# Second attention: routing of each group of rows one step sooner, scatter from step 9

## What was changed

Within the steps, a group's work for the experts moves: normalising from j = 2 to j = 1 (and behind the statistics of the tile's delta), transposes and logits from j = 3 to j = 2, the choice and the ranks from j = 0 of the next group to j = 3, the places and weights from j = 1 to j = 0. The rounds of the scatter begin at step 9, no longer 10; their order is the same. GpSimd's small power for the normalising (`deviation`) moves from behind a round to between its second and third transfer; for the last group it stays ahead of the round. `scatter` is split for this into `tails` and `send`.

```diff
--- before.py
+++ after.py
@@ -1113,6 +1113,10 @@
         nc.vector.tensor_copy(self.slots[:, (it * 2 + q) % self.RING, :], self.slots_f[:, :]).then_inc(self.slots_ready, 1)
 
     def scatter(self, pool, it, q, xn, k, turn, done):
+        self.tails(pool, it, q, xn, k, turn, done)
+        self.send(pool, it, q, xn, k, range(GT))
+
+    def tails(self, pool, it, q, xn, k, turn, done):
 
         m, nc = self.m, self.nc
         sent = 16 * GT
@@ -1125,7 +1129,10 @@
         nc.gpsimd.tensor_copy(xn[:, :, DEST].bitcast(I32), m.place[:, it * 2 + q, k, :])
         nc.gpsimd.tensor_copy(xn[:, :, WEIGHT], m.weight[:, it * 2 + q, k, :]).then_inc(self.tails_set, 1)
         pool.wait_ge(self.tails_set, turn + 1)
-        for j in range(GT):
+
+    def send(self, pool, it, q, xn, k, tiles):
+        m, slot = self.m, (it * 2 + q) % self.RING
+        for j in tiles:
             n = j * m.K + k
             pool.indirect_dma_start(m.rows_in, bass.IndirectOffsetOnAxis(ap=self.slots[:, slot, n:n + 1], axis=0),
                                     xn[:, j, :], None).then_inc(self.scattered[slot], 16)
@@ -1513,9 +1520,9 @@
     def keys_ready(eng, it, q):
         use_done(eng, bank_free, it, USES * (q - 1) + 6)
 
-    FIRST = 2 * GT + 2
+    FIRST = 2 * GT + 1
     in_order = [(q, k) for q in range(NG) for k in range(m.K)][:NT - FIRST]
-    rounds = in_order + [(NG - 3, 2), (NG - 2, 0), (NG - 3, 3), (NG - 2, 1), (NG - 1, 0), (NG - 2, 2), (NG - 1, 1),
+    rounds = in_order + [(NG - 2, 0), (NG - 3, 3), (NG - 2, 1), (NG - 1, 0), (NG - 2, 2), (NG - 1, 1),
                          (NG - 2, 3), (NG - 1, 2), (NG - 1, 3)]
 
     def run(eng, step):
@@ -1640,7 +1647,7 @@
                 scores(it, r + 1)
             if j == 0 and gexists(it, g + 1):
                 transposes(it, g + 1, xa, xa_ready, ((xt_ready, -1), (xft_ready, -3)), xa_t_made)
-            if j == 3 and gexists(it, g - 1):
+            if j == 2 and gexists(it, g - 1):
                 transposes(it, g - 1, xf[:, (g - 1) % XF, :, :], xf_ready,
                            ((xft_ready, -1),) + (((xt_ready, 2),) if gexists(it, g + 1) else ()), xf_t_made)
             if texists(it, r - 1):
@@ -1654,11 +1661,11 @@
                     outputs(it, r)
             if texists(it, r - 1):
                 projection(it, r - 1)
-            if j == 3 and gexists(it, g - 1):
+            if j == 2 and gexists(it, g - 1):
                 gdone(pe, xft_ready, it, g - 1)
                 rt.make_logits(pe, it, g - 1, xft, gdone)
-            if j == 0 and gexists(it, g - 2):
-                rt.make_ranks(pe, it, g - 2, gdone)
+            if j == 3 and gexists(it, g - 1):
+                rt.make_ranks(pe, it, g - 1, gdone)
 
 
         transposes(0, 0, xa, xa_ready, (), xa_t_made)
@@ -1751,8 +1758,8 @@
                     copy_keys(it, g + 1, f, u + 1 + f)
                 if f == 0 and texists(it, r + 1):
                     exponentials(it, r + 1)
-                if f == 0 and j == 0 and gexists(it, g - 2):
-                    rt.exponentials(act, it, g - 2, gdone)
+                if f == 0 and j == 3 and gexists(it, g - 1):
+                    rt.exponentials(act, it, g - 1, gdone)
                 if j == 1 and gexists(it, g + 1):
                     take_apart(it, g + 1, f, u + 1 + f, (0, 1))
                 if j == 2 and gexists(it, g + 1):
@@ -1845,8 +1852,8 @@
 
         def step(it, r):
             g, j = r // GT, r % GT
-            if j == 0 and gexists(it, g - 2):
-                rt.choose(dve, it, g - 2, gdone)
+            if j == 3 and gexists(it, g - 1):
+                rt.choose(dve, it, g - 1, gdone)
             if j == 3 and gexists(it, g + 2):
                 apply_a(it, g + 2)
             if texists(it, r + 1):
@@ -1854,7 +1861,7 @@
             if j == 2 and gexists(it, g + 2):
                 dve.wait_ge(added_by_pool, (g + 3) * GT - BY_DVE)
                 statistics(it, g + 2, stats_a, mv_a, vare_a, steps_a)
-            if j == 1 and gexists(it, g - 2):
+            if j == 0 and gexists(it, g - 2):
                 rt.place_rows(dve, it, g - 2, gdone)
                 rt.weigh(dve, it, g - 2, gdone)
             if texists(it, r - 2):
@@ -1864,10 +1871,10 @@
             if j == 1 and gexists(it, g - 1):
                 tdone(dve, x_ready, it, g * GT - 1)
                 statistics(it, g - 1, stats_f, mv_f, vare_f, steps_f)
-            if j == 2 and gexists(it, g - 1):
-                apply_f(it, g - 1)
             if texists(it, r - 1):
                 delta_statistics(it, r - 1)
+            if j == 1 and gexists(it, g - 1):
+                apply_f(it, g - 1)
 
         nc.vector.memset(v_bd[:, :, :, :, :], 0.0).then_inc(prepared, 1)
         dve.wait_ge(prepared, 1)
@@ -1931,13 +1938,18 @@
 
             if j == 2 and 0 <= g - 4 < NG - Routing.RING:
                 rt.mark_sent(pool, it, g - 4)
-            last_group = j == 1 and g == NG
-            if last_group:
-                deviation(it, g - 1, vare_f, rstd_f, steps_f, xf_ready, rstd_f_ready)
+            norm = j == 1 and gexists(it, g - 1)
+            early = 0 if g == NG else GT // 2
             if 0 <= r - FIRST < len(rounds):
                 q, k = rounds[r - FIRST]
-                rt.scatter(pool, it, q, xf[:, q % XF, :, :], k, r - FIRST, gdone)
-            if j == 1 and gexists(it, g - 1) and not last_group:
+                if norm and early == 0:
+                    deviation(it, g - 1, vare_f, rstd_f, steps_f, xf_ready, rstd_f_ready)
+                rt.tails(pool, it, q, xf[:, q % XF, :, :], k, r - FIRST, gdone)
+                rt.send(pool, it, q, xf[:, q % XF, :, :], k, range(early))
+                if norm and early > 0:
+                    deviation(it, g - 1, vare_f, rstd_f, steps_f, xf_ready, rstd_f_ready)
+                rt.send(pool, it, q, xf[:, q % XF, :, :], k, range(early, GT))
+            elif norm:
                 deviation(it, g - 1, vare_f, rstd_f, steps_f, xf_ready, rstd_f_ready)
             if j == 2 and gexists(it, g + 2):
                 deviation(it, g + 2, vare_a, rstd_a, steps_a, xa_ready, rstd_a_ready)
```

## What the kernel has to compute

```python
    x = x + _L1_xattn_ref(_layernorm(x, axis=-1), ctx_2048, mask_BxS2_ik0, L1_xattn_Wq, ...)
    x = x + _L1_ffn_ref(_layernorm(x, axis=-1), L1_ffn_gate_w, ...)
# of _L1_ffn_ref:
        logits = x @ gate_w.T + gate_b
        topk_logits, topk_idx = jax.lax.top_k(logits, K)          # K = 4 of E = 32
        topk_weight = jax.nn.softmax(topk_logits.astype(jnp.float32), axis=-1)
        flat_idx = topk_idx.reshape(-1)
        xs = jnp.repeat(x, K, axis=0)
        order = jnp.argsort(flat_idx)
        xt = xs[order]
```

## Baseline

| what | before |
|---|---|
| median of three runs | 1749.4 us (1749.31 to 1752.35) |
| the profiled execution, its own time | 1751.74 us |
| its span | 1750.0 us |
| busy over the span | PE 87%, DVE 76%, ACT 62%, POOL 62% |
| POOL, lines 1916 and 1922 (each step) | 0.73 us and about 0.55 us |
| POOL, one indirect transfer (line 1130) | 0.96 us or a little more, 0.30 us to the next |
| the first and the last round begin | 1177.69 us, 1410.46 us |
| TensorE's granted clock, 1178 to 1308 us | 1.00 |
| TensorE's granted clock, 1344 to 1386 us | 0.58 |

### Its profile

One profiled execution on the slowest core, in us unless ns is written; L12 is line 12 of the kernel. 1 busy time (PEld: TensorE's weight loads), 2 busy tenths in 40 slices (PEclk: granted clock), 3 DMA queues, 4 the chain that ended last, 5 costly groups with the idle time before them and its releaser, 6 DMA issues. The chain is left out here.

```text
span 1750.0 us, 43930 instructions
## 1 busy us (share of the span) xinstructions
PE 1515.2 (87%) x14968; PEld 1225.8 (70%) x14968; DVE 1334.4 (76%) x2901; ACT 1079.1 (62%) x3276; POOL 1088.8 (62%) x1111
## 2 busy tenths in 40 slices
PE   4999999999999999997997853899886249999966
PEld 3788888888888888874666741556555149999955
DVE  3899989999998999985654543588888338888876
ACT  2888888888888888872334631565552036666610
POOL 2676766676766666663764764437777736666642
PEclk9999999999999999997999985999998569999989
DMA  6500000000000000003235636102222855555557
GB/s 182 180 20 17 14 20 20 20 20 20 20 13 18 20 20 20 17 2 122 81 109 183 195 114 192 49 17 84 93 72 88 294 180 168 168 168 161 170 195 287
DMA packets 103083, 167.67 MB, mean 96 GB/s; under 512 B 20224, under 2 KB 75981, under 8 KB 102481
## 3 DMA queue, kind: packets, MB, share of 16 engines
q1 hardware_dynamic: 77136, 105.37, 19.3%
q0 software_dynamic: 22272, 56.15, 8.7%
q10 hardware_dynamic: 3456, 3.34, 0.6%
HBM read 95.31 MB, written 75.76 MB: 98 GB/s over the span
## 5 line engine op out<-in xcount | busy, mean ns | idle before, releaser
L438 POOL TENSOR_TENSOR w_down<-w_down,attn_rsum 128x1024 f32<-128x1024 f32 x256 | 484.0, 1895 | 236.4 <-DVE attn_rsum L397 235.4
L366 ACT ACTIVATE w_down<-attn_ps_s,attn_negmax 128x256 f32<-128x256 f32 x1024 | 469.5, 499 | 1.8 <-DVE attn_negmax L391 1.8
L402 DVE COPY w_down<-attn_ps_t 128x1024 f32<-128x1024 f32 x256 | 312.2, 1220 | 40.7 <-PE attn_ps_t L288 37.0
L391 DVE TENSOR_REDUCE attn_negmax<-attn_ps_s 128x4 f32<-128x1024 f32 x256 | 309.7, 1210 | 42.3 <-PE attn_ps_s L276 41.8
L961 POOL DMA_INDIRECT l_by_token<-layer_arena x240 | 240.2, 1001 | 146.1 <-issue 100.9
L276 PE MATMUL attn_ps_s<-ctx_d,attn_q_sb 64*128 64x256 f32 x2048 | 280.3, 386 | 2.9 <-ACT w_down L366 2.2
L302 PE MATMUL attn_ps_qo<-w_down,attn_vb 128*64 128x256 f32 x2048 | 250.4, 386 | 1.5 <-DVE w_down L402 1.3
L366 ACT ACTIVATION_READ_ACCUMULATOR w_down<-attn_ps_s,attn_negmax 128x1 f32 x1024 | 238.7, 233 | 0.0
L1130 POOL DMA_INDIRECT l_rows_in<-layer_arena,l_routing_group_slots x192 | 190.7, 993 | 57.6 <-issue 43.9
L288 PEld LDWEIGHTS attn_ps_t<-ident,w_down 64*128 64x128 f32 x4096 | 169.0, 139 | 77.5 <-issue 71.5
L276 PEld LDWEIGHTS attn_ps_s<-ctx_d,attn_q_sb 64*128 64x128 f32 x2048 | 210.4, 190 | 5.6 <-issue 2.9
(11 more groups left out here) (210 smaller groups left out, 2421.2 us busy)
## 6 DMA issues: line engine op xcount, KB each, us to landing
layer_arena<-l_rows_in SPq DMA_DIRECT2D x240, 136.0 KB, 2.3
w_gu<-l_by_token SPq DMA_DIRECT2D x32, 512.0 KB, 10.1
ctx_d<-in_ctx SPq DMA_DIRECT2D x64, 128.0 KB, 2.7
layer_arena<-l_by_token SPq DMA_DIRECT2D x32, 256.0 KB, 2.8
w_gu<-in_w_gu SPq DMA_DIRECT2D x16, 512.0 KB, 4.7
l_rows_in<-zeros SPq DMA_DIRECT2D x1, 4352.0 KB, 36.9
x_sb<-in_x SPq DMA_DIRECT2D x32, 128.0 KB, 2.4
w_down<-in_w_down SPq DMA_DIRECT2D x1, 4096.0 KB, 12.2
```

The lines of the kernel that those rows point to most:

```text
L366: last = nc.scalar.activation(prob[:, n % 4, c, :], ps_s[:, n % 2, c, :], ACT.Exp, bias=negmax[:, n % 2, c:c + 1], accum_out=sums[:, n % 2 ...
L391: nc.vector.tensor_reduce(negmax[:, n % 2, :], ps_s[:, n % 2, :, :], AX.X, ALU.max, negate=True).then_inc(max_ready, 1)
L402: nc.vector.tensor_copy(prob_t[:, n // 2 % 2, n % 2, :, :, :].rearrange("p k c (d s) -> p d (k c) s", d=2), ps_t[:, :, :, :].rearrange("p ...
L438: nc.gpsimd.tensor_tensor(prob[:, n % 4, :, :], prob[:, n % 4, :, :], rsum[:, n % 2, :].unsqueeze(2).to_broadcast([P, 4, A_N]), ALU.mult). ...
```

## Expected

The prediction took GpSimd's scatter to pace the second attention at 32.7 us a group. Longer loop +4 us, seventh group's round 0 about +1, GpSimd's waits gone -3: sum +2 us, giving 1751.5 us, range 1742 to 1762.

## Timing with the edit

The kernel now needs 1.2% more time.

The change made the kernel slower: 1772.5 us (median of 7 runs, 1770.6 to 1776.3) against 1751.7 us (8 runs, 1748.1 to 1755.4), a ratio of 1.0121, 95% interval 1.0106 to 1.0136. The profiled execution took 1767.15 us with a span of 1765.4 us, 15.4 us more than the span before.

A forecast was written before the change was run, and what follows sets the result against it.

The forecast's parts named there:

- The prediction's premise: Second attention from the tenth step: GpSimd's four scatter rounds pace each group at 32.7 us; other engines wait inside that.
- The end of the attention: Last group's round 0: GpSimd arrives about 5 us sooner but waits those 5 us for the weights, so nothing gained.
- about 1 us of waiting ahead of the seventh group's round 0: Scatter on GpSimd: this round comes in the very step that makes its places, costing about +1 us.
- The loop: VectorE from choice to normalising, 24.4 us, plus TensorE from normalised rows to logits, 9.0 us: 33.4 us a group.
- The way from normalised rows to logits: TensorE's transposes and logits, now sharing a step with two key projections: about 9 us, where it was about 5.
- 0.7 us longer: Each group's period, 33.4 us against GpSimd's 32.7 us; counted six times, +4 us.
- What was to come back: GpSimd's waits for VectorE after its heaviest step, some 0.6 us a group, would go: -3 us.

## Looking back

### Why the prediction was wrong

The prediction was 1751.5 us, 1742 to 1762, and the kernel took 1772.5 us.

**Main cause, and what shows it.** Transposes and logits of a group were moved into the step in which TensorE already makes the keys, and there they wait for rows that VectorE normalises at the very end of the step before. TensorE and VectorE wait for each other once a group, and GpSimd waits for VectorE. With normalising sooner and the choice at its old place, moving only transposes and logits one step sooner as well took the kernel from 1757.8 to 1778.2 us. In the changed kernel itself, putting one key projection (1.9 us) behind the logits took 1772.5 to 1762.1 us, and VectorE's wait for TensorE in that step from 2.05 to 0.34 us. The scatter's earlier start is not the main cause: with it undone alone the kernel still took 1768.1 us. The prediction's premise was that GpSimd sets the pace and the others wait inside it. Of VectorE that was hardly so: it stood still only 1.0 us in the group from step 17 to 21, so a new wait of 2.05 us could not hide.

**The end of the attention: right.** The prediction said that a round less ahead of the last group's round 0 would only make GpSimd wait about 5 us there. It waited 5.05 us for the weights, and the last round's start moved by as much as that round 0 (14.8 and 14.7 us), so the round that starts a step sooner brought nothing at the end. The about 1 us of waiting ahead of the seventh group's round 0 was measured as 1.21 us.

**The loop: found, its own length right, its excess mis-sized.** The prediction made the loop 24.4 us on VectorE and 9.0 on TensorE, 33.4 us. With TensorE at full clock but for the last 2 us a group took 33.6 us (step 17 to 21; between the choices at 1222.76 and 1256.37 it was 24.9 us to the end of the normalising and 8.7 from there). The way from normalised rows to logits, "about 5" us before by the prediction, was that short only from the start of the transposes (5.1); from the end of the normalising it was 5.8 to 6.3 us. The sum does not use it. But the 33.4 us was set against 32.7 us, one group read off the timeline; the mean of the four from step 13 to 29 was 32.0 before. In the changed kernel the same four took 33.9 on average. The term "0.7 us longer" measured 1.9 us (7.6 us in four groups), of which some 0.7 us a group is the clock, below. One period is not the pace when the periods differ by a microsecond.

**The clock: left out.** The groups from step 13 to 17 and from 21 to 25 took 34.8 and 35.0 us; against the 33.6 us of the one between them that is 2.7 us together, an estimate of what the clock cost. The rows of the windows after (duration; busy time of PE, PEld, DVE, ACT, POOL; TensorE's granted clock; DMA share; GB/s) for the same place in two groups:

```profile
1267.00:1272.00 5.00, 2.31 (x23) 1.35 (x22) 4.39 (x15) 1.90 (x3) 3.80 (x7) 0.94 0.45 133
1272.00:1277.00 5.00, 5.00 (x40) 2.67 (x41) 3.22 (x8) 1.89 (x3) 4.32 (x7) 0.72 0.31 115
1302.00:1307.00 5.00, 2.31 (x23) 1.35 (x22) 4.39 (x15) 1.93 (x3) 3.80 (x7) 1.00 0.16 56
1307.00:1312.00 5.00, 5.00 (x43) 2.76 (x44) 4.68 (x12) 3.31 (x5) 4.31 (x7) 1.00 0.22 84
```

and TensorE's timeline at that place, in a group at full clock and in one that fell:

```profile
1238.27 0.41 PE L1618 MATMUL layer_banks<-ident,layer_arena 128*128 128x128 f32 x2 [2.69 <-DVE layer_arena L1830]
1238.51 1.91 PE L1579 MATMUL layer_banks<-layer_arena,w_q 128*128 128x512 f32 x4
...
1271.87 0.66 PE L1618 MATMUL layer_banks<-ident,layer_arena 128*128 128x128 f32 x2 [2.69 <-DVE layer_arena L1830]
1272.32 3.13 PE L1579 MATMUL layer_banks<-layer_arena,w_q 128*128 128x512 f32 x4
```

With the places ahead of the tile's work on VectorE at j = 0, TensorE stands still 2.69 us there in five groups, where it stood still 0.4 to 0.6 us before. In two of the five the granted clock falls from full (2.4 GHz) to the lower of its two levels (1.2 GHz) at the end of that wait, and a query projection takes 3.13 us instead of 1.91. Before the change the clock stayed at 1.00 from 1112 to 1308 us. The Trainium skill, in "TensorE: Matmul & The Clock Gate", Part 1, "What's actually happening", says that "the default state is throttled, and activity releases the throttle"; these rows agree: with TensorE at work again the clock was back at 1.00 from 1277 to 1282 us.

**Steps 6 to 9: not counted.** The prediction took the loop to bind from step 10 on, six times. In those four steps the changed kernel already lost 4.9 us on GpSimd. VectorE lost 2.8 of them: from its addition to the projection (line 1823 before, 1830 after) in step 6 to the one in step 10 it took 30.6 us before (1144.25 to 1174.87) and 33.4 after (1142.83 to 1176.25), with the wait of 2.05 us for TensorE inside. The rest is GpSimd's, which had been sending the first round since 1172.52, in a step that held none before. With the rounds begun at step 10 again this point was 5.7 us late all the same, the clock having fallen there, so this split holds for the one execution. With normalising alone moved, 0.4 us was lost there, and with transposes and logits moved too, both with the rounds from step 10, 4.7 us.

**What was to come back: did not.** The prediction gave back 3 us because GpSimd would no longer wait for VectorE after its heaviest step. It waits more now: 2.8 us ahead of step 12's, 16's, 20's and 24's first instruction, where the heaviest step of VectorE (logits waited for, choice, normalising for the attention) now ends. The heavy step had moved, not gone.

Put together from the trace of the changed kernel: +4.9 us in steps 5 to 9, +1.3 in 10 to 12, +7.6 in 13 to 28, +2.8 in 29 to 32; and -1.4 us with which this execution entered step 5, -0.4 us in the drain: 14.8 us at the experts' first transpose. The timed runs lost 21 us, some 5 us more than the profiled one. The mean granted clock of the changed kernel's executions runs against their spans (0.941 at 1763.9 us, 0.933 and 0.934 at 1772.7 and 1774.5 us), so it is likely that more of the groups fell to the lower clock in those; that is argued, not shown.

### What to carry to other kernels

Before a piece of work is put a step sooner on several in-order engines, follow the whole way round: from the last thing that one engine does in a step, through everything that the other has queued ahead of the answer, and back; and compare that with the mean period over several groups, not with one. An order in which two engines each keep a full step between handing over and asking back has slack that busy shares do not show. TensorE and VectorE each had nearly the same busy time per group before and after (28.9 and 29.3 us, 28.0 and 27.4 us, steps 13 to 29), and the kernel lost 1.2%. Moving a prerequisite sooner is cheap only if its consumer stays where it was: the rows normalised sooner cost about 6 us, the transposes taken along with them about 16 to 20 more.

### What the runs showed that was not expected

- The parts of the change do not add up. By the medians: normalising alone +6 us; with transposes and logits +25; with the choice and places sooner as well +15; with the rounds from step 9, the whole change, +21. With normalising, transposes and logits already sooner, the choice and places a step sooner as well made the kernel 10 us faster. The likely reason is that the places left VectorE's step j = 1, which ends in the normalising that TensorE waits for (3.81 us with them in it, 1.37 us in the changed kernel).
- An equal idle time of TensorE, 2.69 us, came with a fall of the granted clock in two groups and with none in three others; the work in the groups was the same. In the kernel before, a longer one of 3.01 us (ahead of 1134.97 us) came with none. What decides it is open.
- Moving 1.9 us of TensorE's work behind the logits gained 10.4 us, moving 3.8 us (and ScalarE's exponentials ahead of its copies) gained 1.5 us, which is within the spread of the runs.
